# Causal attention with one row-maximum and one semaphore per head, and new order tables for three engines

## The chip, the cores and the metric

The kernel runs on 8 cores of one Trainium2 chip, all with the same program. Time is device microseconds (us) of the slowest core, as a median of several executions. A core has a matmul engine (PE, whose weight loads are listed as PEld), a vector engine (DVE), an activation engine (ACT), POOL and the DMA queues. Each runs its own list of instructions in order, and the engines meet only at semaphores. Matmuls write into eight banks of a small memory, PSUM (512 f32 per partition and bank), out of which DVE and ACT read.

## The reference, cut to what matters

The model has two layers, each an attention and a feed-forward part. The change touches only the first, the causal attention of layer 0 (16 heads of 64, 1024 tokens, 4 sequences):

```
scores = jnp.einsum('bach,baCh->bacC', k, q)          # k, q, v: projections of x for each head a
causal = jnp.tril(jnp.ones((n, n), dtype=bool))
masked = jnp.where(causal, scores, jnp.float32(-MASK_VAL))
attn = jax.nn.softmax(masked / np.float32(np.sqrt(D_HEAD)), axis=-1)
z = jnp.einsum('bacC,baCh->bach', attn, v)
out = jnp.einsum('aeh,bach->bce', W_O, z)
```

Everything behind it (a feed-forward part, an attention with 16 heads of 8, and six layers of local attention) is left as it is and needs its result.

## The kernel before

The program is a row of phases, with a barrier of all engines between them: a normalisation, the causal attention (function `causal_attention_phase`), then the rest. Each core does one sequence's causal attention whole, in f32.

The 16 heads are worked in 8 pairs, n = 0 to 7, and the 1024 rows of a pair in 8 tiles, t = 0 to 7, of 128 rows. Tile t sees (t+1)·128 columns, so tile 7 is eight times as wide as tile 0. The work of a pair is cut into pieces with short names, which stand in the order tables and in this text; `S5` is the piece of tile 5:

- On PE: `R0 R1 C0 C1` (projections, 512 columns each, L487), `W0 W1` (values, L490), `S0`..`S7` (scores of a tile for both heads, L505), `Ttc` (chunk c of the transposes of tile t's probabilities, up to four 128x128 blocks, L516), `V0`..`V3` (probabilities by values for tiles 2d and 2d+1, L528), `WO0 WO1` (output projection, L536).
- On DVE: `M0`..`M7` (add the mask to the diagonal block, L554, then the row maximum of both heads, L556), `Nt` (reciprocal of the row sums, L568, and scaling of the first head's probabilities, L571), `Ptc` for odd chunks (copies of transposes out of PSUM, L563), `KW` (L575), `Y` (L582).
- On ACT: `E0`..`E7` (exponent of the two heads, one instruction for each and a read of its sum, L613), `At` (scaling of the second head, L605), `Ptc` for even chunks (L622), `KR`, `KC` (L598, L600), `ZK` (L628).

For each of the three engines three tables fix the order (`CA_..._HEAD`, the steady table, `CA_..._TAIL`): a steady table lists every piece once, with an offset that says of which pair, and is walked again and again; the head table serves the first pair, the tail table the last two. `CA_BANK` says which of two shared banks the projections and V and WO pieces use.

A tile's softmax is a chain over all three engines: S, M, E, then N and A, then the transposes T, their copies P, and V. The scores of tiles 4 to 7 take all four score banks (`wide`), so S of the next tile waits until E of this one is done (`CA_FREE`, semaphore `exp_done`): S4, M4, E4, S5, M5, E5 and so on follow one another. T of a tile waits for N and A of that tile (`unit_done`), and for the copy two chunks back, which frees its bank (`t_copied`). E waits for the maxima of both heads by one semaphore, `max_done`.

Of the kernel before, what the change touches and what calls it, by code (L numbers as in the profile page):

```python
# [144 lines left out]
def norm0_phase(nc, keep):  # L145
# [3 lines left out]
    with ExitStack() as ctx:  # L149
# [24 lines left out]
        with nc.Block() as block:  # L174
# [105 lines left out]
            def _(act):  # L280
# [9 lines left out]
                for g in range(NORM_STEPS):  # L290
# [10 lines left out]


CA_FIRST, CA_HEAD, CA_TAIL, CA_LAST = -40, 0, 6, PAIRS + 46
CA_TENSOR_HEAD = [("T00", -50), ("T51", -26), ("W1", -16), ("T50", -47), ("V3", -42), ("S1", -100), ("T63", -78),
# [5 lines left out]

CA_TENSOR = [("S3", 0), ("T00", 0), ("V3", -1), ("S4", 0), ("T20", 0), ("T10", 0), ("W0", 0), ("W1", 0), ("T21", 0),
# [4 lines left out]

CA_TENSOR_TAIL = [("V3", -1), ("S4", 0), ("T20", 0), ("W0", 0), ("T10", 0), ("W1", 0), ("T30", 0), ("T21", 0), ("S5", 0),
# [4 lines left out]

CA_SCALAR_HEAD = [("P30", -112), ("A6", -90), ("ZK0", -24), ("KR0", -205), ("A2", -89), ("A3", -147), ("E2", -27),
# [4 lines left out]

CA_SCALAR = [("ZK1", 0), ("P42", 0), ("A5", 0), ("E6", 0), ("A6", 0), ("P51", 0), ("KR0", 1), ("KC0", 1), ("P60", 0),
# [3 lines left out]

CA_SCALAR_TAIL = [("ZK2", -3), ("E0", -2), ("P70", -3), ("E1", -2), ("A0", -2), ("KR1", -2), ("KR0", 3), ("P72", -3),
# [4 lines left out]

CA_VECTOR_HEAD = [("N5", -74), ("N1", -110), ("KW0", -50), ("M4", -26), ("N0", -76), ("P41", -120), ("N4", -12),  # L340
# [3 lines left out]

CA_VECTOR = [("M3", 0), ("N1", 0), ("N2", 0), ("N3", 0), ("M4", 0), ("P10", 0), ("KW0", 0), ("P21", 0), ("KW1", 0),
             ("N4", 0), ("P31", 0), ("M5", 0), ("P41", 0), ("N5", 0), ("Y1", -1), ("M6", 0), ("Y0", 0), ("P50", 0),
             ("N6", 0), ("P52", 0), ("M7", 0), ("P61", 0), ("P63", 0), ("N7", 0), ("M0", 1), ("M1", 1), ("N0", 1),
             ("P71", 0), ("M2", 1), ("P73", 0)]

CA_VECTOR_TAIL = [("P63", 1), ("N7", 1), ("M0", 2), ("M1", 2), ("P71", 1), ("N0", 2), ("M2", 2), ("P73", 1), ("M3", 2),  # L350
                  ("N1", 2), ("N2", 2), ("N3", 2), ("M4", 2), ("P10", 2), ("KW0", 2), ("P21", 2), ("KW1", 2), ("N4", 2),
                  ("M5", 2), ("P31", 2), ("P41", 2), ("N5", 2), ("Y1", 1), ("M6", 2), ("P50", 2), ("Y0", 2), ("N6", 2),
                  ("P52", 2), ("M7", 2), ("P61", 2)]

CA_BANK = {"R0": 0, "C0": 1, "C1": 0, "R1": 0, "V3": 0, "W0": 1, "WO1": 1, "V0": 0, "W1": 0, "V1": 0, "WO0": 1, "V2": 1}
DUOS = TILES // 2


# [42 lines left out]
def causal_attention_phase(nc, keep):  # L401
# [7 lines left out]
    with ExitStack() as ctx:  # L409
# [19 lines left out]
        def sem(name):  # L429
            return m.short_sem("ca_" + name, taken)  # L430

        operand_mm = {k: sem(f"operand_mm_{k}") for k in OPERANDS}
        operand_copied = {k: sem(f"operand_copied_{k}") for k in OPERANDS}
        scored, masked, max_done, exp_done = sem("scored"), sem("masked"), sem("max_done"), sem("exp_done")
        t_filled, t_copied = [sem(f"t_filled{k}") for k in range(2)], [sem(f"t_copied{k}") for k in range(2)]
        pv_done, rden_done, znT_done = sem("pv_done"), sem("rden_done"), sem("znT_done")
        unit_done = [sem(f"unit_done{k}") for k in range(2)]
# [22 lines left out]
        with nc.Block() as block:  # L460
# [83 lines left out]
            def _(dve):  # L544
# [3 lines left out]
                def do(n, par, piece):  # L548
                    if piece[0] == "M":
# [38 lines left out]
            def _(act):  # L588

                def do(n, par, piece):  # L590
# [15 lines left out]
                    elif piece[0] == "E":  # L606
                        t = int(piece[1])
                        sc = scores_of(t)
                        act.wait_ge(max_done, TILES * n + t + 1)
                        g = CA_CHUNKS[(t - 3) % TILES][-1]  # L610
                        at_least(act, t_filled[g % 2], chunk_count(n if t >= 3 else n - 1, g) + 1)
                        for h in range(2):
                            last = act.activation(prob[:, (TILES * n + t) % 3, h, 0:(t + 1) * P], sc[:, h, 0:(t + 1) * P], ACT.Exp,  # L613
                                                  bias=neg_max[:, t, h:h + 1], accum_out=den[:, t, h:h + 1])
                        last.then_inc(exp_done, 1)
                    elif piece[0] == "P":
                        t, c = int(piece[1]), int(piece[2])
                        g = CA_CHUNKS[t][c]
                        act.wait_ge(t_filled[0], chunk_count(n, g) + 1)
                        if c < 2:  # L620
                            at_least(act, pv_done, DUOS * n + t // 2 - 1)
                        act.copy(probT[:, t // 2 % 2, 4 * c:4 * c + len(CA_BLOCKS[g]), t % 2, :],  # L622
                                 ps[:, T_BANK, 0:P * len(CA_BLOCKS[g])].rearrange("p (k q) -> p k q", q=P)).then_inc(t_copied[0], 1)
                    else:
                        d = int(piece[2])
                        act.wait_ge(pv_done, DUOS * n + d + 1)
                        at_least(act, o_mm[d // 2], n)
                        act.copy(znT[:, d // 2, 2 * P * (d % 2):2 * P * (d % 2 + 1)], ps[:, F_BANK + CA_BANK[f"V{d}"], 0:2 * P]).then_inc(znT_done, 1)  # L628
# [1365 lines left out]
```

## Time and profile before

| what | value |
|---|---|
| median of 3 runs (lowest, highest) | 1049.9 us (1049.04, 1052.45) |
| the profiled execution: its own time, span of its slowest core (core 4) | 1051.32 us, 1049.5 us |
| causal attention on core 4, first projection to last addition | 28.16 to 323.12 us |
| the whole span: PE, DVE, ACT busy | 91%, 78%, 68% |

The spans of the eight cores lie between 1041.3 and 1049.5 us. In the rows further down, a line of the timeline merges instructions that follow each other on one engine from one line of the code: its start, the time from its first start to its last end, and the count. A product in f32 is two records (two passes), a transpose one. Records of PE overlap, as their ends are modelled; so the rate of PE is read from start to start, and a stall often does not appear as idle time.

### The profile page before, as it was taken

To read this page: it belongs to the slowest core of one execution; us is meant where nothing else is said; L and a number is where in the kernel's file an instruction comes from. 1 tells how busy PE (TensorE), PEld (TensorE's weight loads), DVE (VectorE), ACT (ScalarE), POOL (GpSimd) and SP (SyncE) were. 2 spreads that over 40 slices of the span, in tenths; PEclk is the share of its full clock that TensorE was granted. 3 is DMA by queue.
4 is the path that set the end of the run, shared out by engine and by line. 5 is a ranking of instruction groups with operands and counts; after the bars stand their busy time and mean duration, and the time that the engine had idled before them with its cause. 6 is when DMAs were issued, how large, how long until landed. Compare 5 with 4: busy or idle time off the path is not lost. (4 is left out here: it accounts for less than half of the span.)

```text
span 1049.5 us, 33769 instructions; the slowest of 8 cores (1041.3 to 1049.5 us)
## 1 busy us (share of the span) xinstructions
PE 953.8 (91%) x13315; PEld 625.9 (60%) x13315; DVE 819.6 (78%) x1606; ACT 714.7 (68%) x1390; POOL 435.0 (41%) x647
## 2 busy tenths in 40 slices
PE   1799999999985799998899999999999998999984
PEld 0456665666654234333467676777777676766773
DVE  4577787778775788880898989999999898989842
ACT  1576777677761278885567777777778686777763
POOL 2000000000002544303896767677777676666610
PEclk9899999999998599998899999999999999999996
DMA  4000000000000212200232334343433343413110
GB/s 111 1 1 1 2 1 2 1 2 1 2 1 11 68 56 74 73 4 1 52 97 62 98 87 109 86 120 88 109 85 105 85 107 85 107 49 84 45 46 14
DMA packets 47495, 55.86 MB, mean 53 GB/s; under 512 B 12654, under 2 KB 26732, under 8 KB 47340
## 3 DMA queue, kind: packets, MB, share of 16 engines
q1 hardware_dynamic: 47340, 53.71, 19.5%
q8 instruction: 107, 1.75, 0.7%
q14 instruction: 48, 0.39, 0.1%
HBM read 20.91 MB, written 0.33 MB: 20 GB/s over the span
## 5 line engine op out<-in xcount | busy, mean ns | idle before, releaser
L1552 POOL TENSOR_TENSOR lo_rot<-lo_by_cos,lo_by_sin 128x512 f32<-128x512 f32 x120 | 152.2, 1278 | 88.9 <-DVE lo_by_sin L1768 88.9
L758 POOL TENSOR_SCALAR n_var<-n_meanvar 128x4 f32<-128x4 f32 x2 | 0.8, 382 | 305.7 <-DVE n_meanvar L703 305.7
L1658 PE MATMUL lo_ps<-lo_wqk,lo_xT 128*128 128x512 f32 x240 | 119.5, 617 | 3.2 <-ACT lo_xT L1840 1.6
L1168 DVE TENSOR_REDUCE fa_row_max<-fa_ps 128x1 f32<-128x512 f32 x160 | 101.8, 685 | 23.9 <-PE fa_ps L1089 23.0
L613 ACT ACTIVATE ca_prob<-ca_ps,ca_neg_max 128x256 f32<-128x256 f32 (+7 forms) x128 | 93.9, 740 | 35.0 <-DVE ca_neg_max L556 35.0
L1575 POOL TENSOR_TENSOR lo_unit<-lo_rot,lo_rnorm 128x1024 f32<-128x1024 f32 x60 | 112.9, 1903 | 2.2 <-POOL lo_rnorm L1567 0.2
L1844 ACT ACTIVATE lo_square<-lo_ps 128x512 f32<-128x512 f32 x120 | 72.5, 606 | 43.2 <-PE lo_ps L1658 43.1
L1766 DVE TENSOR_TENSOR lo_by_cos<-lo_ps,lo_tables 128x512 f32<-128x512 f32 x120 | 81.7, 681 | 20.0 <-ACT lo_square L1844 20.0
L1203 ACT ACTIVATE fa_prob<-fa_ps 128x640 f32<-128x640 f32 x128 | 82.8, 704 | 14.3 <-PE fa_ps L1099 9.8
L516 PE MATMUL ca_ps<-ident,ca_prob 128*128 128x128 f32 x576 | 85.1, 282 | 5.7 <-issue 2.7
L516 PEld LDWEIGHTS ca_ps<-ident,ca_prob 128*128 128x128 f32 x576 | 63.2, 142 | 44.7 <-issue 31.6
L556 DVE TENSOR_REDUCE ca_neg_max<-ca_ps 128x2 f32<-128x256 f32 (+3 forms) x64 | 86.9, 1358 | 2.2
L505 PE MATMUL ca_ps<-ca_colT,ca_rowT 64*128 64x512 f32 (+3 forms) x384 | 78.3, 520 | 6.2 <-ACT ca_prob L613 6.1
L1668 PEld LDWEIGHTS lo_ps<-ident,lo_unit 128*128 128x128 f32 x480 | 57.1, 144 | 33.4 <-issue 25.9
L1772 DVE TENSOR_REDUCE lo_sumsq<-lo_square 128x8 f32<-128x512 f32 x120 | 73.5, 670 | 0.0
L528 PE MATMUL ca_ps<-ca_probT,ca_val 128*64 128x256 f32 (+1 forms) x640 | 69.3, 363 | 0.9 <-DVE ca_probT L563 0.9
L1668 PE MATMUL lo_ps<-ident,lo_unit 128*128 128x128 f32 x480 | 64.0, 278 | 3.2 <-POOL lo_unit L1575 3.1
L1875 ACT COPY lo_vrows<-lo_ps 128x512 f32<-128x512 f32 x60 | 34.8, 587 | 45.3 <-PE lo_ps L1663 43.5
L1658 PEld LDWEIGHTS lo_ps<-lo_wqk,lo_xT 128*128 128x128 f32 x240 | 41.7, 194 | 38.2 <-issue 32.4
L563 DVE COPY ca_probT<-ca_ps 128x512 f32<-128x512 f32 x80 | 50.6, 632 | 14.5 <-PE ca_ps L516 14.5
L1663 PE MATMUL lo_ps<-lo_wv,lo_xT 128*128 128x512 f32 x120 | 60.2, 600 | 0.0
L1089 PE MATMUL fa_ps<-fa_colT,fa_rows 64*128 64x512 bf16 x160 | 56.3, 429 | 3.5 <-ACT fa_colT L1213 1.8
(184 smaller groups left out, 2188.0 us busy)
## 6 DMA issues: line engine op xcount, KB each, us to landing
lo_vblocks<-lo_vrows SPq DMA_DIRECT2D x180, 128.0 KB
lo_vblocks<-lo_vrows SPq DMA_DIRECT2D x120, 64.0 KB
lo_wqk<-in_Wqk SPq DMA_DIRECT2D x48, 128.0 KB, 3.0
lo_wv<-in_Wv SPq DMA_DIRECT2D x24, 128.0 KB, 2.9
lo_wo<-in_Wo SPq DMA_DIRECT2D x24, 128.0 KB, 2.6
lo_w<-in_W SPq DMA_DIRECT2D x12, 170.5 KB
l_wqkv<-in_l_w SPq DMA_DIRECT2D x3, 512.0 KB, 10.0
ff_shifted<-y_mid SPq DMA_DIRECT2D x30, 31.8 KB
```

What stands on the lines that cost most here:

```text
L505: last = pe.matmul(sc[:, h, k:e], rowT[par][r, t * P:(t + 1) * P], colT[par][r, k:e], start=True, stop=True)
L516: last = pe.transpose(ps[:, T_BANK + g % 2, k * P:(k + 1) * P], prob[:, (TILES * n + t) % 3, h, j * P:(j + 1) * P], keep.ident[:])
L556: dve.tensor_reduce(neg_max[:, t, :], sc[:, :, 0:(t + 1) * P], AX.X, ALU.max, negate=True).then_inc(max_done, 1)
L613: last = act.activation(prob[:, (TILES * n + t) % 3, h, 0:(t + 1) * P], sc[:, h, 0:(t + 1) * P], ACT.Exp, bias=neg_max[:, t, h:h + 1], acc ...
L1168: dve.tensor_reduce(row_max[:, s, t, k, half:half + 1], shared(piece, n), AX.X, ALU.max).then_inc(reduced, 1)
L1203: act.activation(prob[:, j % 2, :, half * HALF_Q:(half + 1) * HALF_Q], ps[:, S_BANK + 2 * (u % 2):S_BANK + 2 * (u % 2) + 2, 0:HALF_Q], ACT ...
L1552: pool.tensor_tensor(rot[:, g].rearrange("p h d -> p (h d)"), by_cos[:, g], by_sin[:, g], ALU.add).then_inc(rot_done[g], 1)
L1575: pool.tensor_tensor(unit[:, a:b].rearrange("p c h d -> p (c h) d"), rot[:, a:b].rearrange("p c h d -> p (c h) d"), rnorm[:, s, 8 * a:8 * ...
L1658: pe.matmul(bank, tokens, wqk[ls][:, col:col + 512], start=True, stop=True).then_inc(qk_mm[c], 1)
L1668: last = pe.transpose(bank[:, j * P:(j + 1) * P], c[:, j * P:(j + 1) * P], keep.ident[:])
L1766: dve.tensor_tensor(oc, src, table(0, 0, LOC_HD), ALU.mult).then_inc(rot_parts[g], 1)
L1772: dve.tensor_reduce(sumsq[:, s, 8 * g:8 * g + 8], square[:, g].rearrange("p (h d) -> p h d", d=LOC_HD), AX.X, ALU.add).then_inc(sumsq_done ...
```

## The change

DVE now takes the row maximum in two instructions, head 0 and then head 1, each with a semaphore of its own. ACT's exponent of head 0 waits for the first of them and that of head 1 for the second. The mask addition, the exponents and everything else compute what they did. All nine order tables and the table of banks are new; of these the steady table of PE stands here.

```diff
-CA_TENSOR = [("S3", 0), ("T00", 0), ("V3", -1), ("S4", 0), ("T20", 0), ("T10", 0), ("W0", 0), ("W1", 0), ("T21", 0),
...
+CA_TENSOR = [("V0", 0), ("T40", 0), ("WO1", -1), ("T41", 0), ("V1", 0), ("S6", 0), ("R0", 1), ("T42", 0), ("C0", 1),
...
-        scored, masked, max_done, exp_done = sem("scored"), sem("masked"), sem("max_done"), sem("exp_done")
+        scored, masked, exp_done = sem("scored"), sem("masked"), sem("exp_done")
+        max_done = [sem(f"max_done{h}") for h in range(2)]
...
-                        dve.tensor_reduce(neg_max[:, t, :], sc[:, :, 0:(t + 1) * P], AX.X, ALU.max, negate=True).then_inc(max_done, 1)
+                        for h in range(2):
+                            dve.tensor_reduce(neg_max[:, t, h:h + 1], sc[:, h, 0:(t + 1) * P], AX.X, ALU.max, negate=True).then_inc(max_done[h], 1)
...
-                        act.wait_ge(max_done, TILES * n + t + 1)
...
                         for h in range(2):
+                            act.wait_ge(max_done[h], TILES * n + t + 1)
```

What the tables do to the order is seen in the built programs. First PE in a steady pair, from S6 to the first two chunks behind it (L505 is S, L516 T, L536 WO, L487 a projection, and in the changed kernel these are L506, L517, L537, L488). Before:

```order
L505 MATMUL ca_ps<-ca_colT,ca_rowT 128x512 x2
L505 MATMUL ca_ps<-ca_colT,ca_rowT 128x384 x2
L516 MATMUL ca_ps<-ident,ca_prob 128x128 x2
L536 MATMUL ca_ps<-l_wout,ca_znT 128x128 x4
L516 MATMUL ca_ps<-ident,ca_prob 128x128 x4
L487 MATMUL ca_ps<-xnT,l_wqkv 128x512
L516 MATMUL ca_ps<-ident,ca_prob 128x128 x4
L487 MATMUL ca_ps<-xnT,l_wqkv 128x512
L516 MATMUL ca_ps<-ident,ca_prob 128x128 x4
```

And now:

```order
L506 MATMUL ca_ps<-ca_colT,ca_rowT 128x512 x2
L506 MATMUL ca_ps<-ca_colT,ca_rowT 128x384 x2
L488 MATMUL ca_ps<-xnT,l_wqkv 128x512
L517 MATMUL ca_ps<-ident,ca_prob 128x128 x2
L488 MATMUL ca_ps<-xnT,l_wqkv 128x512
L517 MATMUL ca_ps<-ident,ca_prob 128x128 x4
L537 MATMUL ca_ps<-l_wout,ca_znT 128x128 x4
L517 MATMUL ca_ps<-ident,ca_prob 128x128 x8
```

Before, one block of T42 and WO0 stood between S6 and T50 (the first row of four transposes); now R0, T42 and C0 do, and WO0 comes behind T50.

Second PE again, at the turn from one pair to the next, behind S0 and S1 (the first row is R1, the 384 wide score S2, the 512 wide one S3). Before:

```order
L487 MATMUL ca_ps<-xnT,l_wqkv 128x512
L516 MATMUL ca_ps<-ident,ca_prob 128x128 x8
L505 MATMUL ca_ps<-ca_colT,ca_rowT 128x384 x2
L516 MATMUL ca_ps<-ident,ca_prob 128x128 x8
L505 MATMUL ca_ps<-ca_colT,ca_rowT 128x512 x2
L516 MATMUL ca_ps<-ident,ca_prob 128x128 x2
```

And now:

```order
L488 MATMUL ca_ps<-xnT,l_wqkv 128x512
L517 MATMUL ca_ps<-ident,ca_prob 128x128 x8
L488 MATMUL ca_ps<-xnT,l_wqkv 128x512
L517 MATMUL ca_ps<-ident,ca_prob 128x128 x8
L506 MATMUL ca_ps<-ca_colT,ca_rowT 128x384 x2
L506 MATMUL ca_ps<-ca_colT,ca_rowT 128x512 x2
L517 MATMUL ca_ps<-ident,ca_prob 128x128 x6
```

S2 stood between T71 and T72 and S3 behind T73; now both stand together behind T73, and C1 has moved into the transposes.

Third ACT, from E5 (the 768 wide exponents) to A6 (scaling of 896). Before:

```order
L613 ACTIVATE ca_prob,ca_den<-ca_ps,ca_neg_max 128x768 x2
L628 COPY ca_znT<-ca_ps 128x256
L622 COPY ca_probT<-ca_ps 128x2x128
L605 ACTIVATE ca_prob<-ca_prob,ca_rden 128x768
L613 ACTIVATE ca_prob,ca_den<-ca_ps,ca_neg_max 128x896 x2
L605 ACTIVATE ca_prob<-ca_prob,ca_rden 128x896
```

And now:

```order
L615 ACTIVATE ca_prob,ca_den<-ca_ps,ca_neg_max 128x768 x2
L624 COPY ca_probT<-ca_ps 128x4x128
L630 COPY ca_znT<-ca_ps 128x256
L607 ACTIVATE ca_prob<-ca_prob,ca_rden 128x768
L600 ACTIVATE ca_rowT<-ca_ps 128x512
L624 COPY ca_probT<-ca_ps 128x2x128
L615 ACTIVATE ca_prob,ca_den<-ca_ps,ca_neg_max 128x896 x2
L602 COPY ca_colT<-ca_ps 128x512
L607 ACTIVATE ca_prob<-ca_prob,ca_rden 128x896
```

A5 (scaling of 768) stood behind P42, the copy of two blocks; now it stands ahead of it.

## Rows read from the trace of the kernel before

**Rows 1.** Busy time by stage, core 4: steady pairs, sixth to seventh, last pair.

```profile
core 4: us, PE busy (x) PEld busy (x) DVE busy (x) ACT busy (x) POOL busy (x), PEclk, DMA share, GB/s
68.82:243.72 174.90, 172.06 (x1201) 109.42 (x1200) 136.34 (x231) 129.54 (x291) 0.00 (x0) 1.00 0.00 1
243.72:278.14 34.42, 34.09 (x241) 21.95 (x240) 26.94 (x45) 26.41 (x60) 0.00 (x0) 1.00 0.00 1
278.14:323.12 44.98, 38.77 (x291) 26.18 (x290) 30.52 (x52) 27.64 (x61) 0.00 (x0) 1.00 0.00 1
```

**Rows 2.** Timeline of PE in a steady pair.

```profile
176.82 0.92 PE L505 MATMUL ca_ps<-ca_colT,ca_rowT 64*128 64x384 f32 x4
177.67 1.09 PE L516 MATMUL ca_ps<-ident,ca_prob 128*128 128x128 f32 x8
178.69 1.13 PE L505 MATMUL ca_ps<-ca_colT,ca_rowT 64*128 64x512 f32 x4
...
184.79 1.09 PE L516 MATMUL ca_ps<-ident,ca_prob 128*128 128x128 f32 x8
185.72 1.95 PE L490 MATMUL ca_ps<-l_wqkv,xnT 128*128 128x128 f32 x16
187.52 1.61 PE L516 MATMUL ca_ps<-ident,ca_prob 128*128 128x128 f32 x10
...
196.91 1.06 PE L536 MATMUL ca_ps<-l_wout,ca_znT 128*128 128x128 f32 x8
198.42 0.63 PE L516 MATMUL ca_ps<-ident,ca_prob 128*128 128x128 f32 x4 [0.45 <-issue]
...
208.75 0.93 PE L505 MATMUL ca_ps<-ca_colT,ca_rowT 64*128 64x128 f32 x8
```

**Rows 3.** Timeline of ACT and of DVE in the same pair.

```profile
197.11 0.37 ACT L622 COPY ca_probT<-ca_ps 128x256 f32<-128x256 f32 x1 [1.69 <-PE ca_ps L516]
197.38 0.94 ACT L605 ACTIVATE ca_prob<-ca_prob,ca_rden 128x768 f32<-128x768 f32 x1
204.18 0.59 ACT L622 COPY ca_probT<-ca_ps 128x512 f32<-128x512 f32 x1
206.40 1.12 ACT L613 ACTIVATE ca_prob<-ca_ps,ca_neg_max 128x1024 f32<-128x1024 f32 x1 [1.63 <-DVE ca_neg_max L556]
...
203.61 0.43 DVE L554 TENSOR_TENSOR ca_ps<-ca_ps,l_mask 128x256 f32<-128x256 f32 x1 [0.72 <-PE ca_ps L505]
204.07 2.29 DVE L556 TENSOR_REDUCE ca_neg_max<-ca_ps 128x2 f32<-128x2048 f32 x1
```

**Rows 4.** DVE's reductions grouped by shape (count, busy us, mean ns).

```profile
L556 DVE TENSOR_REDUCE ca_neg_max<-ca_ps 128x2 f32<-128x2048 f32 x8 | 18.3, 2292 | 0.3
L556 DVE TENSOR_REDUCE ca_neg_max<-ca_ps 128x2 f32<-128x512 f32 x8 | 5.5, 692 | 0.3
L1168 DVE TENSOR_REDUCE fa_row_max<-fa_ps 128x1 f32<-128x512 f32 x160 | 101.8, 685 | 23.9 <-PE fa_ps L1089 23.0
```

**Rows 5.** Timeline of PE in the first pair: S0, S4, S5, and the next S0.

```profile
33.22 0.93 PE L505 MATMUL ca_ps<-ca_colT,ca_rowT 64*128 64x128 f32 x8
...
41.23 2.50 PE L505 MATMUL ca_ps<-ca_colT,ca_rowT 64*128 64x512 f32 x8 [2.90 <-ACT ca_prob L613]
...
49.20 1.56 PE L505 MATMUL ca_ps<-ca_colT,ca_rowT 64*128 64x512 f32 x8
...
68.82 0.93 PE L505 MATMUL ca_ps<-ca_colT,ca_rowT 64*128 64x128 f32 x8
```

**Rows 6.** Timeline of PE in the last pair: S4, T70, V3.

```profile
287.87 1.35 PE L505 MATMUL ca_ps<-ca_colT,ca_rowT 64*128 64x512 f32 x8
...
313.87 1.06 PE L516 MATMUL ca_ps<-ident,ca_prob 128*128 128x128 f32 x8 [1.82 <-DVE ca_prob L571]
...
317.25 3.46 PE L528 MATMUL ca_ps<-ca_probT,ca_val 128*64 128x256 f32 x32 [0.87 <-DVE ca_probT L563]
```

**Rows 7.** The same V3 on core 2.

```profile
315.47 5.30 PE L528 MATMUL ca_ps<-ca_probT,ca_val 128*64 128x256 f32 x32 [0.88 <-DVE ca_probT L563]
```

More of the change, by code:

```diff
@@ L303 @@
 CA_FIRST, CA_HEAD, CA_TAIL, CA_LAST = -40, 0, 6, PAIRS + 46
-CA_TENSOR_HEAD = [("T00", -50), ("T51", -26), ("W1", -16), ("T50", -47), ("V3", -42), ("S1", -100), ("T63", -78),
[5 rows of a table removed]
-CA_TENSOR = [("S3", 0), ("T00", 0), ("V3", -1), ("S4", 0), ("T20", 0), ("T10", 0), ("W0", 0), ("W1", 0), ("T21", 0),
[4 rows of a table removed]
-CA_TENSOR_TAIL = [("V3", -1), ("S4", 0), ("T20", 0), ("W0", 0), ("T10", 0), ("W1", 0), ("T30", 0), ("T21", 0), ("S5", 0),
[4 rows of a table removed]
-CA_SCALAR_HEAD = [("P30", -112), ("A6", -90), ("ZK0", -24), ("KR0", -205), ("A2", -89), ("A3", -147), ("E2", -27),
[4 rows of a table removed]
@@ L329 @@
-CA_SCALAR = [("ZK1", 0), ("P42", 0), ("A5", 0), ("E6", 0), ("A6", 0), ("P51", 0), ("KR0", 1), ("KC0", 1), ("P60", 0),
[3 rows of a table removed]
-CA_SCALAR_TAIL = [("ZK2", -3), ("E0", -2), ("P70", -3), ("E1", -2), ("A0", -2), ("KR1", -2), ("KR0", 3), ("P72", -3),
[4 rows of a table removed]
-CA_VECTOR_HEAD = [("N5", -74), ("N1", -110), ("KW0", -50), ("M4", -26), ("N0", -76), ("P41", -120), ("N4", -12),
[3 rows of a table removed]
[L345 to L355, printed above, removed]
+CA_TENSOR_HEAD = [("V3", -31), ("T10", -33), ("T40", -91), ("S2", -28), ("C1", -15), ("S6", -7), ("T73", -99), ("W1", -23),
[5 rows of a table added]
@@ new lines @@
+CA_TENSOR = [("V0", 0), ("T40", 0), ("WO1", -1), ("T41", 0), ("V1", 0), ("S6", 0), ("R0", 1), ("T42", 0), ("C0", 1),
[4 rows of a table added]
+CA_TENSOR_TAIL = [("WO0", -1), ("T61", -1), ("T62", -1), ("V2", -1), ("S0", 0), ("S1", 0), ("T63", -1), ("T70", -1),
[4 rows of a table added]
+CA_SCALAR_HEAD = [("P42", -12), ("A1", -92), ("E4", -113), ("P62", -29), ("E0", -76), ("E6", -65), ("KC0", -153),
[4 rows of a table added]
+CA_SCALAR = [("ZK0", 0), ("E5", 0), ("P40", 0), ("ZK1", 0), ("A5", 0), ("KR0", 1), ("P42", 0), ("E6", 0), ("KC0", 1),
[3 rows of a table added]
+CA_SCALAR_TAIL = [("ZK1", -3), ("P51", -3), ("A6", -3), ("P60", -3), ("E7", -3), ("P62", -3), ("A7", -3), ("E0", -2),
[4 rows of a table added]
@@ new lines @@
+CA_VECTOR_HEAD = [("P50", -110), ("N0", -56), ("N5", -121), ("P63", -94), ("N6", -13), ("P31", -145), ("M4", -14),
[3 rows of a table added]
+CA_VECTOR = [("P31", 0), ("M5", 0), ("P41", 0), ("N5", 0), ("Y1", -1), ("M6", 0), ("P50", 0), ("N6", 0), ("P52", 0),
+             ("M7", 0), ("P61", 0), ("Y0", 0), ("N7", 0), ("M0", 1), ("P63", 0), ("M1", 1), ("P71", 0), ("N0", 1),
+             ("P73", 0), ("N1", 1), ("M2", 1), ("M3", 1), ("N2", 1), ("N3", 1), ("P10", 1), ("M4", 1), ("P21", 1),
+             ("KW0", 1), ("KW1", 1), ("N4", 1)]
@@ new lines @@
+CA_VECTOR_TAIL = [("P63", 1), ("M1", 2), ("N0", 2), ("P71", 1), ("N1", 2), ("M2", 2), ("M3", 2), ("P73", 1), ("KW1", 2),
+                  ("N2", 2), ("N3", 2), ("M4", 2), ("P10", 2), ("KW0", 2), ("P21", 2), ("N4", 2), ("M5", 2), ("P31", 2),
+                  ("P41", 2), ("N5", 2), ("M6", 2), ("P50", 2), ("Y1", 1), ("N6", 2), ("P52", 2), ("M7", 2), ("P61", 2),
+                  ("Y0", 2), ("N7", 2), ("M0", 3)]
+CA_BANK = {"R0": 1, "C0": 0, "C1": 1, "R1": 0, "V3": 0, "W0": 1, "WO1": 0, "V0": 1, "W1": 0, "V1": 1, "WO0": 1, "V2": 0}
```

54 rows, old and new, of tables (CA_SCALAR, CA_SCALAR_HEAD, CA_SCALAR_TAIL, CA_TENSOR) are left out of this document.

## The prediction

> **What bounds the kernel now.** The causal attention is one stretch of 295 us out of 1049.5, and what lies behind it starts when it ends, so I read that stretch alone: first the busy times by stage, then the timeline of PE, then those of ACT and DVE. By stage, five steady pairs take 174.90 us, that is 34.98 each, and PE is busy for 172.06 of it at the full clock (1.00, 2.4 GHz), DVE for 136.34 and ACT for 129.54 [rows 1]. A busy PE in this profile hides short stalls, since ends are modelled; from start to start three things can be taken out of a pair.
>
> First, T50 comes late. The eight records of WO0 start at 196.91 and T50 at 198.42, 1.51 us; at the rate of W0 and W1 (16 records from 185.72 to 187.52, 0.1125 each) they take 0.90. So PE stands for 0.61 [rows 2]. It waits for A5, which ends at 198.32, and A5 was not late by its own data: on ACT it stands behind P42, a copy that waited 1.69 us for PE's T42 [rows 3]. Second, ten transposes in front of S5 span 1.61 where eight span 1.09; two more at about 0.11 would make 1.31, so T31 waits 0.30, for the bank that P21 frees. Third, each visit to the score matmuls (64 rows) costs time at both borders: S3's row is 0.21 longer than S2's (1.13, 0.92) for 128 columns more, so S2's 384 columns are 0.63, but its visit lasts 0.85 (176.82 to 177.67). Eight transposes take 0.93 where W follows and 1.02 where a score follows; at 0.11 each they would be 0.88. So a visit costs 0.22 + 0.05 + 0.09, about 0.35 [rows 2].
>
> Beside PE's stream runs a second bound: the scores of tiles 4 to 7 share their banks, so S, M and E follow one another. For tile 7 the mask starts at 203.61, the maximum takes 2.29 from 204.07, the exponents start at 206.40, and the next pair's S0 at 208.75 is right behind them: ACT waited 1.63 for the maximum [rows 2, 3]. Both bounds are thus nearly equal in a steady pair, and in the first and the last pair, where PE has less to do, the chain alone is left.
>
> **The change part by part.**
>
> The split maximum. From 512 to 2048 elements the reduction grows from 692 to 2292 ns, 1.042 ns an element, with 0.16 fixed; one of a single output, 512 wide, took 685 [rows 4], so the new form is priced by the same line: 0.16 + 0.133(t+1) us for a head of tile t, 1.23 for tile 7. E of head 0 can start after that instead of after both, earlier by 1.07, 0.93, 0.80 and 0.67 us for tiles 7 to 4. The exponent of head 0 runs 1.12 in tile 7 [rows 3], with the read of its sum behind it, so the second maximum is ready about when it ends; I count that wait at 0, with 0.1 a tile as the other end. The added instruction costs DVE 0.16 less what it overlaps with its neighbour (685 ns mean, but 101.8/160 = 636 ns busy [rows 4]), 0.11, or 0.9 us a pair. DVE is busy 27.3 of 34.98 us a pair [rows 1], so 28.2 of about 33.7 afterwards: hidden, unless it lands on the chain, where it would be 0.9 a pair at most. I take 0. What is queued behind ACT's new wait is the second exponent and then a copy P or a scaling A; they waited behind the same maximum before.
>
> The steady tables. S2 moves next to S3, and a visit, 0.35, goes. A5 moves ahead of P42, and two projections stand between S6 and T50 in place of WO0: T50's 0.61 goes, as A5 has only P40 and ZK1 between it and E5. W1 moves between T21 and T30, so P21 has 0.9 more time: T31's 0.30 goes. I laid the new rows of one pair end to end with the durations of the old ones to see what is late next. The tightest places are T70, which waits for A7, which now stands behind ZK2 and P62 on ACT (some 0.2 us to spare), T73 behind P71 on DVE (0.2), and S0 behind E7 (0.3). Without the shorter chain, S7 and S0 would be late by about half a microsecond each. Sum: 0.61 + 0.30 + 0.35 = 1.26 a pair, 33.7 instead of 34.98, five times: 6.3. Bounds: 0.35 a pair if new waits take the place of both old ones (1.8), and 1.6 if some shorter waits, which I left in, go too (8.0).
>
> The sixth pair (34.42 [rows 1]) runs by the tail table; it loses the two stalls, 0.9, and gains no visit.
>
> The first pair. S0 to S4 is chain (33.22 to 41.23, with 2.90 idle before S4 [rows 5]); C1 moves behind S0, but S0 then waits for the copy of C0, and ACT has more in front of E2: I take 0.5, from 0 to 1.6. S4 to S5 takes 7.97 [rows 5], part of it at the half clock: S4 takes 2.50 where the last pair's takes 1.35 [rows 5, 6]. T10 leaves this stretch, 0.44 at the full clock and 0.88 at half, and T31's wait: 0.9. S5 to the next S0 takes 19.62 [rows 5]; the chain loses 0.80 + 0.93 + 1.07 = 2.8 there, but PE's own work then holds: 1.9. Together 3.3.
>
> The last pair takes 44.98 [rows 1]. From S4 to T70 it is 26.00 [rows 6], the chain of four tiles and then A7. The maxima give 3.47. Against it, V3 of the pair before (about 3.4 [rows 6]) now stands between S4 and S5, so that PE needs about 5.4 there (1.35 + 3.4 + six blocks), more than the shortened chain: I give 1.1 back, where V3's whole length would be the other end; and P62 stands between E7 and A7, 0.2 back. That leaves 2.2, from 0 to 3.5. From T70 to the end (9.3 us) nothing changes.
>
> Sum: 6.3 + 0.9 + 3.3 + 2.2 = 12.7 us. The profiled execution took 1051.32 (span 1049.5 and 1.8 around it), 1.4 above the median; taken from the median, 1049.9, it is **1037.2 us**.
>
> **The rivals.**
>
> A, a new wait eats half. ACT now runs E7, ZK2, P62, A7, and T70 waits for A7 while P62 waits for T62, four pieces of PE earlier. If P62 comes 1 us late, each of six pairs loses it: 12.7 - 6 = 6.7, 1043. For it: 0.2 us of room, and the old T50 stall was just such a queue [rows 3]. Against: ACT is busy only 74% [rows 1].
>
> B, the clock. In the first pair, after 2.90 idle, PE runs at the half clock (1.2 GHz) [rows 5]. V3 of the last pair took 5.30 on core 2 and 3.46 on core 4 after the same idle of 0.9 [rows 6, 7]: it can fall there too, and does so on some cores only. If it falls on the slowest core now, the time is some 2.6 us more (1.84 in V3 and up to 0.9 in eight transposes ahead of it at half speed): 1039.8. If on the other hand the idle before S4 of the first pair no longer brings it down, 2.5 are won there (7.97 against 1.35 for S4, 2.0 for 18 blocks, 1.80 for W and 0.30 of stall [rows 2, 5, 6]): 1034.7.
> The Trainium skill, "TensorE: Matmul & The Clock Gate", section "HAM oscillation", says that a gap in PE's work puts the array back on its slow clock and that the work after it then runs slow. By that rule a first pair that keeps its idle time keeps its slow stretch; the trace agrees with 2.50 against 1.35 for S4, but it also shows equal gaps on two cores that end differently.
>
> C, the split does not reach PE: E of head 0 is held by other work on ACT or the exponents still end as late. Then only the visit and some copies are won, 0.35 six times, 2: 1048. Against it, ACT's waits for the maximum [rows 3].
>
> D, slower. Head 0's exponent and head 1's maximum now read PSUM at the same time. If each ran at half speed meanwhile, the second maximum and the first exponent of tile 7 would need 2.3 us side by side, the chain would be as long as before, and DVE would have 5.6 us more a pair (the second maxima of eight tiles), 33.8, all that a pair has: a pair of some 36 us, one more than now, and a time near 1058. It decides where some 2 us a pair are lost on the chain (12.7 over six pairs), a third of those 5.6. Against it: the maximum of tile 7 already runs beside an ACT copy out of PSUM (204.18, 0.59 us), and both have their usual length [rows 3, 4].
>
> **How the numbers follow.** The forecast has 0.55, A 0.18, B 0.08 for the fall and 0.07 for the gain, C 0.07, D 0.05. A change of under 0.3% (3.1 us) cannot be told from none: faster, below 1046.7, is the forecast, A and B, 0.88; C is within it, 0.07; D is slower, 0.05. The range leaves out C and D and reaches from a first pair at the full clock with 1.6 a pair won (1032) to a little over A: 1032 to 1044.
>
> **What would show it.** In the trace of the changed kernel: steady pairs of 33.4 to 34.0 us from S0 to S0; no gap ahead of T50, and 0.1125 a record through WO0; E of head 0 starting about 1.7 us after the mask addition of tile 7 starts, with the second maximum of 1.23 beside it; reductions on the line of rows 4; the stretch ending 12 to 13 us sooner, with 3 of it by the second pair's S0. Wrong would be: T70 or S0 standing behind A7 or E7 in each pair (A), maxima above 1.3 us in tile 7 (D), or pairs of 34.6 (C).

## The result, and the profile after

The changed kernel takes 1034.8 us (median of four executions) against 1049.47 before, a ratio of 0.9851 with a 95% interval of 0.9833 to 0.9869; timed once more later, 1032.71 against 1049.43, 0.9842 (0.9825 to 0.9858). One of the four executions, 1160.34, was disturbed, and the ratio leaves it out. The profiled execution took 1036.01, with a span of 1034.2 on core 5; the page's busy lines are PE 92%, DVE 80% (1670 instructions, 823.0 us, where it had 1606 and 819.6) and ACT 69%.

By stage on core 5, as [rows 1] had it for core 4: five steady pairs, the sixth, the last.

```profile
core 5: us, PE busy (x) PEld busy (x) DVE busy (x) ACT busy (x) POOL busy (x), PEclk, DMA share, GB/s
63.73:230.50 166.77, 166.77 (x1202) 110.21 (x1201) 138.50 (x271) 129.34 (x292) 0.00 (x0) 1.00 0.00 1
230.50:264.20 33.70, 33.57 (x240) 21.77 (x239) 28.00 (x56) 26.50 (x60) 0.00 (x0) 1.00 0.00 1
264.20:306.62 42.42, 39.38 (x296) 26.91 (x294) 30.37 (x59) 27.42 (x61) 0.00 (x0) 1.00 0.00 1
```

A steady pair takes 33.35 instead of 34.98, and PE is now busy for the whole of it (166.77 of 166.77). DVE has 0.43 more a pair. Over all cores:

| stage (mean of 8 cores, us) | before | after | won | predicted |
|---|---|---|---|---|
| first pair, first projection to second S0 | 39.51 | 36.82 | 2.69 | 3.3 |
| five steady pairs | 174.91 | 166.77 | 8.14 | 6.3 |
| sixth to seventh | 34.40 | 33.70 | 0.70 | 0.9 |
| last pair | 45.63 | 42.42 | 3.21 | 2.2 |
| the causal attention | 294.45 | 279.72 | 14.73 | 12.7 |

The timeline of PE from behind S6 to S7 in a steady pair, the place of the old stall ahead of T50 [rows 2] (the rows are R0, T42, C0, T50, WO0, T51 with T52, S7):

```profile
186.53 1.12 PE L488 MATMUL ca_ps<-xnT,l_wqkv 128*128 128x512 f32 x2
187.49 0.38 PE L517 MATMUL ca_ps<-ident,ca_prob 128*128 128x128 f32 x2
187.71 1.02 PE L488 MATMUL ca_ps<-xnT,l_wqkv 128*128 128x512 f32 x2
188.57 0.60 PE L517 MATMUL ca_ps<-ident,ca_prob 128*128 128x128 f32 x4
189.01 1.06 PE L537 MATMUL ca_ps<-l_wout,ca_znT 128*128 128x128 f32 x8
189.90 1.04 PE L517 MATMUL ca_ps<-ident,ca_prob 128*128 128x128 f32 x8
190.87 1.99 PE L506 MATMUL ca_ps<-ca_colT,ca_rowT 64*128 64x512 f32 x8
```

No idle time stands in brackets, and the starts show none either: WO0 to T51 is 0.89 for eight records (it was 1.51 from WO0 to T50), T50 0.44 for four. Through a whole pair every step is the rate of its kind, or a border between the 64-row scores (and V) and the 128-row work.

ACT and DVE at tile 7 of the same pair, against [rows 3]:

```profile
185.21 0.94 ACT L607 ACTIVATE ca_prob<-ca_prob,ca_rden 128x768 f32<-128x768 f32 x1
...
194.69 1.11 ACT L615 ACTIVATE ca_prob<-ca_ps,ca_neg_max 128x1024 f32<-128x1024 f32 x1 [0.63 <-DVE ca_neg_max L558]
195.70 0.19 ACT L615 ACTIVATION_READ_ACCUMULATOR ca_prob<-ca_ps,ca_neg_max 128x1 f32 x1
195.80 1.11 ACT L615 ACTIVATE ca_prob<-ca_ps,ca_neg_max 128x1024 f32<-128x1024 f32 x1
```

```profile
192.91 0.43 DVE L555 TENSOR_TENSOR ca_ps<-ca_ps,l_mask 128x256 f32<-128x256 f32 x1 [0.84 <-PE ca_ps L506]
193.37 2.36 DVE L558 TENSOR_REDUCE ca_neg_max<-ca_ps 128x1 f32<-128x1024 f32 x2
```

E7 starts 1.78 after the mask addition (2.79 before), and its second exponent follows the read of the first sum without a wait. A5 ends at 186.15, 2.4 ahead of T50.

The reductions and exponents by shape, against [rows 4] (count, busy us, mean ns, idle before):

```profile
L558 DVE TENSOR_REDUCE ca_neg_max<-ca_ps 128x1 f32<-128x1024 f32 x16 | 18.8, 1220 | 0.3
L558 DVE TENSOR_REDUCE ca_neg_max<-ca_ps 128x1 f32<-128x512 f32 x16 | 10.3, 686 | 0.3
L615 ACT ACTIVATE ca_prob<-ca_ps,ca_neg_max 128x1024 f32<-128x1024 f32 x16 | 17.7, 1110 | 5.0 <-DVE ca_neg_max L558 5.0
```

1220 ns is what the prediction's line gave (1.23) for tile 7, though the exponent of the other head runs beside the second of them.

### The profile page after: what moved, and what is told of

The parts are those of the page before. It is cut to its first block and busy times, and to the rows that moved or that the text cites. A ratio compares the mean times of both kernels' runs of the same rounds, so it can differ in the third digit from the quotient of the medians.

```text
span 1034.2 us, 33833 instructions; the slowest of 8 cores (1022.5 to 1034.2 us)
## 1 busy us (share of the span) xinstructions
PE 948.2 (92%) x13315; PEld 627.1 (61%) x13315; DVE 823.0 (80%) x1670; ACT 713.7 (69%) x1390; POOL 434.1 (42%) x647
## 5 line engine op out<-in xcount | busy, mean ns | idle before, releaser
L558 DVE TENSOR_REDUCE ca_neg_max<-ca_ps 128x1 f32<-128x256 f32 (+7 forms) x128 | 91.0, 753 | 2.2
L517 PEld LDWEIGHTS ca_ps<-ident,ca_prob 128*128 128x128 f32 x576 | 64.7, 141 | 33.4 <-issue 22.7
L517 PE MATMUL ca_ps<-ident,ca_prob 128*128 128x128 f32 x576 | 83.3, 279 | 1.0 <-issue 0.5
L506 PE MATMUL ca_ps<-ca_colT,ca_rowT 64*128 64x512 f32 (+3 forms) x384 | 75.0, 509 | 3.4 <-ACT ca_prob L615 2.6
L1670 PEld LDWEIGHTS lo_ps<-ident,lo_unit 128*128 128x128 f32 x480 | 56.7, 143 | 34.1 <-issue 26.8
```

What stands on the lines that cost most here:

```text
L506: last = pe.matmul(sc[:, h, k:e], rowT[par][r, t * P:(t + 1) * P], colT[par][r, k:e], start=True, stop=True)
L517: last = pe.transpose(ps[:, T_BANK + g % 2, k * P:(k + 1) * P], prob[:, (TILES * n + t) % 3, h, j * P:(j + 1) * P], keep.ident[:])
L558: dve.tensor_reduce(neg_max[:, t, h:h + 1], sc[:, h, 0:(t + 1) * P], AX.X, ALU.max, negate=True).then_inc(max_done[h], 1)
L1670: last = pe.transpose(bank[:, j * P:(j + 1) * P], c[:, j * P:(j + 1) * P], keep.ident[:])
```

## The experiments

**The split without the tables.** The code of the split maximum in the kernel before, with its old tables and banks.

```diff
-                        dve.tensor_reduce(neg_max[:, t, :], ..., negate=True).then_inc(max_done, 1)
+                        for h in range(2):
+                            dve.tensor_reduce(neg_max[:, t, h:h + 1], ..., negate=True).then_inc(max_done[h], 1)
```

> The old tables, with the split maximum and its two semaphores alone. Theory (two bounds that are nearly equal: PE's own stream with its queue stalls, and the chain S, M, E): the chain gets shorter but PE's stream keeps the stall ahead of T50 (0.61, a queue on ACT) and the one ahead of T31 (0.30); only the short waits behind E7, A7 and KC1 go, 0.3 together, so a steady pair is 34.6 to 34.7 us instead of 34.98. The first and the last pair, which are chain, win about 1.5 and 3. Together 1043 to 1045 us. Rival 1 (the split is the whole gain): a steady pair of about 33.4 and 1035. Rival 2 (the tables are the whole gain, the split does nothing): 34.98 and 1049.

1049.3 against 1052.12, ratio 0.9978 (0.9959 to 0.9997): some 2 us won, where 5 to 7 had been expected (1043 to 1045). A steady pair takes 34.78, 0.20 less, within the expectation. PE still stands ahead of T50 (WO0 and T50):

```profile
193.37 1.06 PE L537 MATMUL ca_ps<-l_wout,ca_znT 128*128 128x128 f32 x8
194.87 0.63 PE L517 MATMUL ca_ps<-ident,ca_prob 128*128 128x128 f32 x4 [0.45 <-issue]
```

So C's outcome, a split that hardly reaches PE, is what the old order gives, though in a steady pair it is PE's own order that holds it back. The first and the last pair fell short of the 1.5 and 3 expected. In the first, S0 to S4 won 0.67 and S5 to the next S0 0.45; in the last, S4 to T70 won 0.98 and S0 to S4 lost 0.13. ACT's rows in the last pair (ZK1, E6), in this run and then in the kernel before, show why:

```profile
297.81 0.38 ACT L630 COPY ca_znT<-ca_ps 128x256 f32<-128x256 f32 x1 [1.99 <-PE ca_ps L529]
298.08 1.01 ACT L615 ACTIVATE ca_prob<-ca_ps,ca_neg_max 128x896 f32<-128x896 f32 x1
...
302.25 0.37 ACT L628 COPY ca_znT<-ca_ps 128x256 f32<-128x256 f32 x1 [2.17 <-PE ca_ps L528]
303.11 1.01 ACT L613 ACTIVATE ca_prob<-ca_ps,ca_neg_max 128x896 f32<-128x896 f32 x1 [0.49 <-DVE ca_neg_max L556]
```

E6 stands behind ZK1, and ZK1 waits 1.99 for V1 on PE. That wait was there before too, 2.17, with only 0.49 behind it for the maximum. Ahead of E4, E5 and E7 ACT waited 0.83, 0.30 and 0.30 for theirs, 1.92 in all, so the 3.47 that the prediction gave to the maxima of this pair was not to be had in the old order.

**The tables without the split.** The changed kernel with one maximum and one semaphore for both heads, as before.

> The new tables, with one maximum over both heads and one semaphore as before. Theory of two bounds: the chain has its old length, so the scores of tiles 5, 7 and the next pair's S0 come late by some 0.35, 0.5 and 0.85 us in the new order; nearly all that PE's order wins is lost again, a steady pair of 34.8 to 35.3, and 1047 to 1053 us. Rival 2 (the tables alone): 33.4 a pair and about 1035 to 1037. Rival 1 (the split alone): 34.98 and 1049, which is the same as the theory here; the run before this one tells those two apart.

1054.5, ratio 1.0036 (1.0005 to 1.0067): slower than the kernel before by a little. A steady pair takes 35.12, as expected. PE at S7 and at S0:

```profile
202.33 1.99 PE L505 MATMUL ca_ps<-ca_colT,ca_rowT 64*128 64x512 f32 x8 [0.38 <-ACT ca_prob L613]
...
209.51 0.93 PE L505 MATMUL ca_ps<-ca_colT,ca_rowT 64*128 64x128 f32 x8 [0.80 <-ACT ca_prob L613]
```

From start to start S7 is 0.45 late, S0 0.87 and S5 0.36, with 0.09 in short ones: 1.77, which is 35.12 less 33.35. Alone the split wins 0.20 a pair and the tables lose 0.14; together they win 1.63. PE's order and the chain of softmax each hold the pair at about 35 us.

**A5 ahead of P42 in the old order,** without and with the split.

```diff
-... ("ZK1", 0), ("P42", 0), ("A5", 0), ("E6", 0) ...
+... ("ZK1", 0), ("A5", 0), ("P42", 0), ("E6", 0) ...
```

> The old kernel with one maximum; in ACT's steady table alone A5 and P42 change places, so that A5 no longer waits for T42. Theory of two bounds: the stall of 0.61 ahead of T50 goes, but S7 then waits for E6 and S0 for E7, which were only 0.2 and 0.05 us ahead, so a steady pair wins 0.1 to 0.2 (34.8) and the kernel about 1 us. Rival (stalls of PE add up whatever the chain does): 34.37 a pair, 3 to 4 us won, 1046.

> The old tables with both: A5 ahead of P42 in ACT's steady table, and the split maximum. Theory of two bounds: with the shorter chain the stall ahead of T50 comes out whole, a steady pair of 34.0 to 34.1, that is 0.6 less than the split alone, and about 1040 us. Rival (the swap is worth the same with and without the split): its gain over the split alone equals that of the swap in the old kernel.

Without the split 1051.19, ratio 0.9995 (0.9973 to 1.0018), a pair of 34.83, 0.15 less. That is the number expected, but not by the waits expected: S7 is 0.03 late and S0 no later than before, and it is C0, behind T51, that is 0.35 late, with T52 another 0.10. With the split 1049.9, ratio 0.997 (0.995 to 0.9991), and a pair of 34.66, only 0.11 less than the split alone: the expectation of 34.0 to 34.1, and of 1040 us, missed. PE with the split (WO0, T50, R0, T51, C0):

```profile
194.61 1.06 PE L537 MATMUL ca_ps<-l_wout,ca_znT 128*128 128x128 f32 x8
195.50 0.60 PE L517 MATMUL ca_ps<-ident,ca_prob 128*128 128x128 f32 x4
195.94 1.02 PE L488 MATMUL ca_ps<-xnT,l_wqkv 128*128 128x512 f32 x2
196.80 0.60 PE L517 MATMUL ca_ps<-ident,ca_prob 128*128 128x128 f32 x4
197.66 1.13 PE L488 MATMUL ca_ps<-xnT,l_wqkv 128*128 128x512 f32 x2 [0.26 <-DVE xres L584]
```

T50 is on time (0.89 behind WO0), but C0 is 0.42 late, and T52 0.10: C0 writes the bank that WO0 filled, and waits for Y0, which stands on DVE behind the maxima of tile 6:

```profile
194.92 2.09 DVE L558 TENSOR_REDUCE ca_neg_max<-ca_ps 128x1 f32<-128x896 f32 x2
196.93 0.68 DVE L584 TENSOR_TENSOR xres<-ca_ps,xres 128x512 f32<-128x512 f32 x1
```

So the old order hides a second stall behind the first, on another engine. My theory, that the chain alone had kept the swap from paying, fell, in the run without the split as well; the order and the bank behind T50 did.

**The tables' parts, each undone alone in the changed kernel:** S2 back on a visit of its own ahead of C1, A5 back behind P42, W1 back ahead of T21.

```diff
-... ("T71", 0), ("C1", 1), ("T72", 0), ("T73", 0), ("S2", 1), ("S3", 1) ...
+... ("T71", 0), ("S2", 1), ("C1", 1), ("T72", 0), ("T73", 0), ("S3", 1) ...
...
-... ("ZK1", 0), ("A5", 0), ("KR0", 1), ("P42", 0), ("E6", 0) ...
+... ("ZK1", 0), ("KR0", 1), ("P42", 0), ("A5", 0), ("E6", 0) ...
...
-... ("W0", 1), ("T21", 1), ("W1", 1), ("T30", 1) ...
+... ("W0", 1), ("W1", 1), ("T21", 1), ("T30", 1) ...
```

> The changed kernel; in PE's steady table alone S2 moves back between T71 and C1, so that it is a visit to the score matmuls of its own again. Theory (PE's stream is now the only bound of a steady pair, with no slack to hide in): a pair grows by the price of the visit, 0.35, from 33.35 to 33.7. Rival (some wait elsewhere absorbs it, or S2 and S3 apart cost nothing): 33.35 to 33.45.

> The changed kernel; in ACT's steady table alone A5 stands behind KR0 and P42 again. Theory: P42 waits for T42, which PE reaches after S6 and R0, so A5 ends about 0.9 us behind the place that T50 has in PE's stream: the pair grows by that, to 34.2, and the exponent E6 behind it is hidden. Rival 1 (the old stall's size is its price): 0.6, 33.95. Rival 2 (the stall only moves to where another wait stood anyway, as it did with the old tables, where taking it away gave 0.11 to 0.15): 33.45 to 33.55.

> The changed kernel; in PE's steady table alone W1 stands ahead of T21 again, as W0, W1, T21, T30, T31. Theory: T31 then has only T21 and T30 between itself and the copy P21 that frees its bank, and stands about 0.2 to 0.3 us, as it did before: 33.55 to 33.65 a pair. Rival (with M4 split and P10 now ahead of M4, P21 is early enough): 33.35.

Steady pairs of 33.96, 34.30 and 33.65: 0.61, 0.95 and 0.30 more (times of one execution each: 1042.15, 1040.69, 1039.79). The first was expected at 0.35. From start to start 0.40 of its 0.61 is the visit (S2 and S3 take 1.91 apart and 1.70 together, C1 0.10 more behind a score, T71 0.09 more ahead of one); the other 0.20 is T10, which now comes too early and starts as its scaling A1 ends. For the second, PE (C0, T50) and ACT (KR0, P42, A5):

```profile
196.08 1.02 PE L488 MATMUL ca_ps<-xnT,l_wqkv 128*128 128x512 f32 x2
197.85 0.63 PE L517 MATMUL ca_ps<-ident,ca_prob 128*128 128x128 f32 x4 [0.75 <-issue]
...
196.06 0.60 ACT L600 ACTIVATE ca_rowT<-ca_ps 128x512 f32<-128x512 f32 x1 [2.38 <-PE ca_ps L488]
196.55 0.37 ACT L624 COPY ca_probT<-ca_ps 128x256 f32<-128x256 f32 x1
196.81 0.95 ACT L607 ACTIVATE ca_prob<-ca_prob,ca_rden 128x768 f32<-128x768 f32 x1
```

C0's two records take 0.86 at their rate, and T50 starts 1.77 behind them, as A5 ends at 197.76. It is a queue like the old one, A5 behind copies that wait for PE and T50 behind A5, but not the same: here A5 stands behind KR0 too, and the wait, 2.38, is KR0's for R0. A5's place, worth 0.11 to 0.15 in the old order, is worth 0.95 in the new one.

**The clock in the first pair.** Of the changed kernel's cores only 1, 3, 4 and 5 took 8.0 from S0 to S4; the others took 9.9 to 10.2. From S4 to S5 only 1 and 4 took 4.74, the others 6.3 to 6.4. The kernel before had such a spread already: S4 to S5 took 5.55 on cores 2 and 7 and 7.08 to 8.36 on the other six, core 4 of [rows 5] among them. First R1 with C1, and W0, on core 0 and W0 on core 4; then cores 5 and 4 by stretch (S4 to S5):

```profile
34.13 3.23 PE L488 MATMUL ca_ps<-xnT,l_wqkv 128*128 128x512 f32 x4
...
44.73 1.91 PE L491 MATMUL ca_ps<-l_wqkv,xnT 128*128 128x128 f32 x8
...
42.71 1.06 PE L491 MATMUL ca_ps<-l_wqkv,xnT 128*128 128x128 f32 x8
```

```profile
39.98:46.36 6.38, 6.38 (x38) 5.62 (x39) 5.01 (x10) 3.22 (x7) 0.00 (x0) 0.73 0.01 3
...
40.94:45.68 4.74, 4.74 (x38) 3.98 (x38) 4.54 (x9) 3.30 (x7) 0.00 (x0) 1.00 0.01 3
```

The four projection records take 3.23 on core 0 and 1.98 on core 5, W0's eight records 1.91 on core 0 and 1.06 on core 4. The mean granted clock from S4 to S5 is 0.73 on core 5 and 1.00 on core 4, after the same idle of 2.6, so there it is PE's clock. Ahead of S4 only the lengths of the records tell of it: the view gives core 0 a granted clock of 1.00 from S0 to S4. To test that it is the idle time, matmuls whose result nothing uses were put into it: 4 ahead of the first S0, 20 ahead of the first S4. The changed kernel ran again beside it.

```diff
+                    if (piece, n) == ("S0", 0):
+                        keep_busy(pe, keep, ps[:, T_BANK, :], 4)
+                    if (piece, n) == ("S4", 0):
+                        pe.wait_ge(operand_copied["C1"], 1)
+                        keep_busy(pe, keep, ps[:, F_BANK + CA_BANK["C1"], :], 20)
```

> The changed kernel once more, beside the two that follow, on the same chip: some 14 to 15 us under the kernel before.

> The changed kernel with matmuls that compute nothing of use in the two holes of PE in the first pair: 4 ahead of S0 (0.8 us of idle) and 20 ahead of S4 (2.6 us), into banks that are free there. Theory (in the first pair the time hangs on the clock: on four of eight cores S0 to S4 took 9.9 instead of 8.0 us because the hole ahead of S0 left the array at 1.2 GHz, and S4 to S5 took 6.35 instead of 4.75 where it fell again): S4 to S5 takes 4.75 on all cores, S0 to S4 8.0 on more of them; the stretch gets 1.5 to 3.5 us shorter on the slowest core, and the kernel as much. Rival (the holes do not decide the clock): no change, or 0.3 us slower where the filling delays S4.

1029.79 us (ratio to before 0.9824, 0.9794 to 0.9853) beside 1032.71. PE on core 5, from the fillers to W0:

```profile
38.33 2.35 PE L47 MATMUL ca_ps<-identb 128*128 128x256 bf16 x20
41.03 1.35 PE L511 MATMUL ca_ps<-ca_colT,ca_rowT 64*128 64x512 f32 x8 [0.35 <-ACT ca_prob L620]
42.31 0.66 PE L522 MATMUL ca_ps<-ident,ca_prob 128*128 128x128 f32 x4
42.80 1.06 PE L496 MATMUL ca_ps<-l_wqkv,xnT 128*128 128x128 f32 x8
```

S4 to S5 is 4.75 on all eight cores, S0 to S4 8.0 to 8.6, and the first pair 34.89 in the mean, against 36.72 for the changed kernel in the same session. With the idle time filled the clock stayed up behind S4 on every core, and so it did in the three profiles further down that have the same fillers; without them it fell on six of eight in both profiles of the changed kernel. This is the fastest version measured; its interval overlaps that of the changed kernel. Of the 2.9 us between the two times the causal attention shows 1.8 in the mean; where the rest comes from is open.

**More fillers, and where their gain went.** Fillers in the first normalisation as well (8, 4 and 6 matmuls) let the projections ahead of the first S0 take 2.72 instead of 4.5 on six cores.

> The same, with more such matmuls in the normalisation phase ahead (8, 4 and 6, in holes of 2.1, 1.2 and 2.1 us). Theory: the array is at 2.4 GHz when R0 starts, R0 and C0 take 1.7 instead of 3.4 us, and S0 to S4 takes 8.0 on all cores: another 1.5 to 2.5 us won over the run before this. Rival: the filling in the normalisation delays its own matmuls and the barrier, so that nothing more is won.

The causal attention came to 276.15, 1.6 less again, but the time to 1032.5 (0.9838, 0.9823 to 0.9853). The loss lies far behind: in the local attention, from 490 to 985 us, PE stands with no cause that the views name (issue) for 7.95 us a core in the mean, against 4.2 with 24 fillers and 5.1 and 4.1 in the two profiles of the changed kernel. From its first to its last matmul the local attention is 5.5 longer than with 24 fillers, so these stalls are 3.8 of it. The same place in the kernel with 24 fillers and in that with 42, core 6 (64x64 scores, then a projection):

```profile
506.36 1.67 PE L1696 MATMUL lo_ps<-lo_kT,lo_qT 64*32 64x64 f32 x128
507.96 1.12 PE L1670 MATMUL lo_ps<-lo_wv,lo_xT 128*128 128x512 f32 x2
```

```profile
504.81 1.62 PE L1698 MATMUL lo_ps<-lo_kT,lo_qT 64*32 64x64 f32 x128
508.37 1.12 PE L1672 MATMUL lo_ps<-lo_wv,lo_xT 128*128 128x512 f32 x2 [1.94 <-issue]
```

Two more runs asked whether an earlier start or the number of instructions ahead does it: 24 fillers in the first pair and 18 in PE's idle time at the start of the second normalisation (42 again, at another place); and all 42 with 24 there (66).

> The changed kernel with the fillers of the first pair (4 ahead of the first S0, 20 ahead of the first S4) and 18 more in PE's idle time at the start of the second normalisation, behind the causal attention. With that PE has as many matmuls ahead of the local attention (42 more than the changed kernel) as the kernel with early fillers, but the attention starts no earlier. Theory (place in the program): the stalls of PE in the local attention for which the profile shows no cause (mean over the cores 4.2 us with 24 fillers, 7.95 with 42) depend on how many instructions stand ahead; then they are 7 to 8.5 us here too, at the same instructions, and the time is 1032 to 1034. Rival (an earlier start of the later phases meets something else): they stay at about 4.2, and the time is 1029 to 1030. The causal attention takes 277.8 by both.

> The kernel with fillers in the first normalisation and in the first pair, and 24 more at the start of the second normalisation, so 66 matmuls more than the changed kernel ahead of the local attention. Theory (place in the program): the unexplained stalls of PE in the local attention lie at other instructions than with 42 and their sum is another than 7.95 us, somewhere from 3.5 to 10; if it is near 4, the time is about 1028.5, 277.8 less 1.6 for the attention stretch against the kernel with 24 fillers. Rival (earlier start): about 8 us again, and 1032.5. The causal attention takes 276.2 by both.

With 42 at the other place: attention 277.7, the stalls 8.0 us a core, and those over 0.9 us at the same instructions as with early fillers (counting PE's matmuls from zero, behind numbers 3552, 4668, 6028, 8375, 11094 and 12453, not every one on every core), time 1034.95 (0.9844, 0.9806 to 0.9882). So the number ahead decides where they fall, not the start. The row in this kernel:

```profile
510.89 1.12 PE L1671 MATMUL lo_ps<-lo_wv,lo_xT 128*128 128x512 f32 x2 [1.88 <-issue]
```

With 66 they lie elsewhere but for the first (3552, 5040, 10107, on some cores 8747 or 11465) and sum to 5.8 to 8.8 on cores 0 to 3; 1032.77 (0.9835, 0.9806 to 0.9865). So the early fillers win 1.6 us in the attention, and the place at which later instructions come to stand takes 3.8 in the mean. How to choose that place stays open.

What ends these stalls the traces do show. The profile lists a DMA queue that carries instructions (here the changed kernel's: packets, MB, share):

```profile
q8 instruction: 107, 1.75, 0.7%
```

These are packets of 16 KB. With 42 early fillers, on core 6, one of them runs from 505.87 to 506.97, and the projection that stood 1.94 starts at 508.37, 1.40 behind its end. It is so each time: of the 201 stalls over 0.9 us from 490 to 985 us, on eight cores in seven profiles (the kernel before, the changed kernel twice, and the four with fillers), all end 1.20 to 1.62 us behind the end of such a packet, where some 6% of PE's starts at large do. So PE stands there for its instructions, as far as the times tell. This is a match in time; no run changed the loading itself.

## Why it came out this way

**The two bounds.** The prediction's first part holds: PE's stream and the chain S, M, E were nearly equal in a steady pair, and neither half of the change wins without the other. What it gave for the tables alone, S7 and S0 late by half a microsecond each, measured 0.45 and 0.87, and S5 with 0.36.

**The steady term was mis-sized:** 1.26 a pair against 1.63, which over five pairs is 1.84 of the 2.0 us by which the attention beat the sum (14.73 for 12.7). The three parts that it counted are gone, T50's 0.61, T31's 0.30 and S2's visit, 0.40 rather than 0.35. What it left in, "some shorter waits", went too: start to start the kernel before has 0.10 at R1, 0.15 at T70 and 0.05 at S0 beyond the rates, 0.30 a pair. With these the sum is 1.61. The upper bound of 8.0 for five pairs was passed by a little, at 8.14. Undone one by one in the new order the parts cost 0.61, 0.95 and 0.30, 1.86 together. W1's part brings back T31's 0.30 as it was; the other two make stalls that the old order did not have, so a price read as a stall of one order need not hold in another.

**The visit's price.** S2's visit alone costs 0.40 with unchanged work, all of it at the borders between the 64-row scores and 128-row matmuls. The Trainium skill, "TensorEngine Tiling (Array Packing)", section "Key Properties", says that a change of the tiling mode drains the array; the 0.09 to 0.10 at a border in this trace agrees.

**The added instruction on DVE** was put at 0.11 and hidden. It cost 0.43 of busy time a pair, about 0.05 for each of eight, and no wait of PE for DVE is seen in a steady pair.

**The sixth pair** gave 0.70 for 0.9.

**The first pair.** The step that failed is S0 to S4: 0.5 was expected, and core 4 before and core 5 after take the same, 8.01 and 7.99. The two halves of the change cancel there: the split alone brings it to 7.34 and the tables alone to 8.59 (core 0 of either run). Between E1 and E2 ACT now runs C1's copy, A0, A1 and R1's copy, where it ran R1's copy and A0; the prediction named this and gave it too little weight. The mean over the cores rose from 8.05 to 8.98, as half of them now run R1 and C1 at about 0.6 of the rate (3.23 against 1.98). S4 to S5 won 1.14 in the mean (0.9 expected). At the full clock it won 0.81, from 5.55 on cores 2 and 7 before to 4.74 on 1 and 4 after; the prediction's 7.97 is core 4, one of the six whose clock fell. S5 to the next S0 won 2.24 (1.9 expected), [rows 5] with 19.62 against 17.37 on every core. The stretch ahead of S0 gave 0.25.

**The last pair** won 2.55 where the clock had not fallen before, for 2.2. The timeline of PE, core 5: S4, V3, S5, T63, T70.

```profile
273.29 1.35 PE L506 MATMUL ca_ps<-ca_colT,ca_rowT 64*128 64x512 f32 x8
274.57 3.46 PE L529 MATMUL ca_ps<-ca_probT,ca_val 128*64 128x256 f32 x32
...
278.77 1.56 PE L506 MATMUL ca_ps<-ca_colT,ca_rowT 64*128 64x512 f32 x8
...
296.42 0.44 PE L517 MATMUL ca_ps<-ident,ca_prob 128*128 128x128 f32 x2
297.37 1.07 PE L517 MATMUL ca_ps<-ident,ca_prob 128*128 128x128 f32 x8 [0.51 <-issue]
```

S4 to T70 is 24.08 for 26.00 [rows 6], 1.92 of the 2.2 expected; the split alone takes 0.98 off it and the tables alone add 0.51. V3 stands where the prediction put it, and S4 to S5 takes 5.48 (5.4 expected); PE then runs on until T63, and of the chain's length only the wait ahead of T70 is left, 0.51 of idle time. The 0.63 that S0 to S4 gave there was in no step. The mean of 3.21 holds the clock's part: V3 of the last pair took 5.30 on core 2 before [rows 7] and 3.46 on all cores after.

**The rivals.** A fell: in a steady pair T70 and S0 follow the work ahead of them with no wait. The place that the prediction called tight was right for the order in which one maximum serves both heads, where S0 waits 0.80 for E7. D fell: 1220 ns a maximum and 1110 an exponent side by side. C's outcome is that of the split with the old tables, and C is false of the whole change. B came both ways at once: behind the idle time ahead of S4 the clock fell on six cores and stayed on two, as it had in the kernel before, and in the last pair it no longer fell. Its rule, the Trainium skill's "TensorE: Matmul & The Clock Gate", "HAM oscillation", that a long gap in PE's work brings the clock down and the work behind it runs slow, agrees with the filled gap (no core fell); a gap of 2.6 alone did not decide it, since two cores kept the full clock through it.

## What to carry to other kernels

When two bounds of a loop are nearly equal, price them together: here a shorter chain alone won 0.2 a pair, a better order alone lost 0.14, and both won 1.63. Read a stall's worth from start to start and then ask what stands behind it, for taking T50's 0.61 away in the old order gave 0.11, as a bank held by another engine's queue came next. And short waits that repeat in every pair (0.05 to 0.15) belong in the sum.

## What the runs showed of the hardware

Equal programs with equal gaps end in different clocks on different cores: after 2.6 idle, S4 to S5 of the first pair took 4.74 on two cores and 6.34 to 6.38 on six, and the slowest core sets the time. They are not the same cores each time: 1 and 4 kept the full clock in one profile of the changed kernel, 0 and 7 in the other.

Matmuls added early move stalls that lie hundreds of microseconds behind. They come at the same few instructions on different cores, those over 0.9 us up to 2.7 long, some behind a run of 128 small matmuls that takes 1.6 us, and they move when the number of instructions ahead changes (4.2, 7.95, 8.0 us in all with 24, 42, 42 added). The Trainium skill, "Runtime: NRT & Kernel Launch", section "Instruction fetch mechanics", says that an engine's instructions are brought in by blocks while it runs and that crossing a block's border is mostly hidden. The traces agree with both: the stalls end 1.20 to 1.62 us behind a 16 KB packet of the instruction queue (201 of 201), and of some 78 such packets on a core from 490 to 985 us only one to seven end in a stall over 0.9 us. What makes those few come late no run shows.
